# Route counts moved ahead of the head roots, the last residual moved from TensorE to a transfer and an add, and a fused attention and mixer kernel's first tiles reordered

## The chip, the cores and the metric

The kernel runs as one launch on the 8 cores of one Trainium2 chip. Each core handles 64 of the 512 positions of each of the 4 rows; nothing is exchanged between cores. The metric is the device time of the slowest core in microseconds, here the median of three runs. The engines are TensorE (PE), VectorE (DVE), ScalarE (ACT), GpSimd (POOL) and SyncE (SP, which issues transfers). Each has its own instruction queue, in order, and they wait for each other through semaphores.

## The reference

```python
x = x + xattn(layernorm(x), ctx)      # x, ctx: (4, 512, 512)
x = x + ffn(layernorm(x), ...)

def xattn(inp, w):                    # both quantised to fp8 by the global maximum
    return einsum('bmk,bkn->bmn', fp8_qdq(inp), fp8_qdq(w))

def ffn(x, ...):                      # the sequence axis is the 4 rows: l = 4, batch = 512
    x = silu(x_prev * conv_w[:, 0] + x * conv_w[:, 1])      # x_prev: the row before
    q, k, v, g = silu(x @ Wq), x @ Wk, x @ Wv, x @ Wg       # 16 heads; q and k rotated
    scores = softmax(einsum('bhld,hdr->bhlr', v, router_w)) # 2 routes
    onehot = one_hot(argmax(scores))
    norm = 1 / cumsum(onehot, over l)                       # where it is above 0
    qk = (q * scores * onehot * norm) . (k * onehot), causal, * HDK ** -0.5
    o = per-head layernorm(qk @ v)
    return (silu(g) * o) @ Wout
```

## The kernel before, in words

A core's 256 own tokens are two tiles of 128: tile 0 holds rows (positions in the mixer's sense) l = 0 and 1, tile 1 holds l = 2 and 3, 64 tokens each. In the second half of the kernel a position l is spread over 128 partitions: its 64 tokens with the first half of the channels, and the same 64 tokens with the second half. All orders are written out by hand, one list of calls for each engine.

The first 45 us, which the diff leaves alone, load all of x and ctx, find both maxima, and quantise. ctx becomes three fp8 tensors: `ctx_z` (ScalarE), `ctx_a` (VectorE, L526) and `ctx_c`, a clip of `ctx_a` (VectorE, L532). `attend(t, "z" | "a" | "c")` on TensorE (L876) multiplies tile t with each of them into `ps_x[t]`. Then:

- `add_x1(t)` (VectorE, L551 to L555) adds the product to x and takes the moments; `root(t)` (GpSimd, L731) takes the inverse root; `normalise(t)` (VectorE, L559) applies it; `turn(t)` (TensorE, L886) transposes the tile.
- `tap_here`, `tap_ahead` (ScalarE, L317, L325) and `conv(t)` (VectorE, L570, L576) form the convolution over positions; `conv_silu(t)` (ScalarE, L332) gives `y`.
- `project_qk(l)`, `project_v(l)`, `project_g(l)` (TensorE, all L894) multiply `y` with the weights; `take_qk`, `take_v` (L345), `take_gate` (ScalarE) drain the banks. `centre_wv` (TensorE, L859) and `take_wv` (ScalarE, L311) prepare the v weights; each projection of v needs all eight pieces.
- `winners(t)` (GpSimd, L785 to L796) compares the routes of pairs of positions (`same`) and counts equal ones (`count`). `dots(t)` and `coefficients(t)` (VectorE, L601 to L614 and L621 to L626) use them; `weigh(l)` (VectorE, L636 to L645) forms `o`.
- `square_o(l)` (ScalarE, L362), `variance(l)` (VectorE, L651), `head_root(l)` (GpSimd, L779) give the per-head scale; `gated` (VectorE, L658) and `gate(l)` (VectorE, L663) form `z`.
- `turn_z(l)` (TensorE, L927), `take_z(l)` (ScalarE, L367), `project_out()` for l = 0 and 1 (TensorE, L936) and `project_late(l)` for l = 2 and 3 (TensorE, L942) multiply with Wout. `residual(l)` (TensorE, also L942) adds x1 of tile 1 into the late banks by a product with the identity. `finish()` (VectorE, L670) and `finish_late(l)` (ScalarE, L372) write `res`, and SP sends it out.

`keep_warm(n)` (TensorE, L822) is n products with an identity whose result nobody reads. `link` makes an engine wait for its own last instruction.

Of the kernel before, what the change touches and what calls it, by code (L numbers as in the profile page):

```python
# [11 lines left out]
def xattn_ffn_kernel(nc: bass.Bass, x, ctx, mask, w_qk, w_v_turned, w_g, w_o, c_consts, out):  # L12
# [32 lines left out]
    with ExitStack() as es:  # L45
# [45 lines left out]
        same, dot, coef = (sb(n, [P, PAIRS, HALF_H]) for n in ("same", "dot", "coef"))  # L91
        osq = sb("osq", [P, L, HALF_H, HDV + 1])
# [79 lines left out]
        s_store = sem("s_store")  # L172
# [17 lines left out]
        s_z, s_Z, s_ze, s_E, s_out, s_outL = sem("s_z"), sem("s_Z"), sem("s_ze"), sem("s_E"), sem("s_out"), sem("s_outL")  # L190
# [4 lines left out]
        def _(sp):  # L195
# [22 lines left out]
            sp.dma_start(Wo[:, :, :], w_o).then_inc(s_wo, 16)  # L218
            sp.wait_ge(s_out, 1)
            sp.dma_start(out[0], res[:, 0, :]).then_inc(s_store, 16)  # L220
            for l in (2, 3):
                sp.wait_ge(s_outL, l - 1)
                at = slice((l - 2) * HALF_V, (l - 1) * HALF_V)
                sp.dma_start(out[1, :, at], res[:, 1, at]).then_inc(s_store, 16)
# [3 lines left out]
        def _(act):  # L228
# [140 lines left out]
            def finish_late(l):  # L369

                act.wait_ge(s_E, l)
                nc.scalar.activation(res[:, 1, (l - 2) * HALF_V:(l - 1) * HALF_V], ps_last[l][:, 0:HALF_V],  # L372
                                     ACT.Copy).then_inc(s_outL, 1)

# [11 lines left out]
            nc.scalar.activation(silu_warm[:, :], mhalf[:, 0:1], ACT.Silu)  # L386
# [3 lines left out]
            take_wv(5)  # L390
            tap_here(0, range(K))
# [4 lines left out]
            tap_ahead(0, range(K))  # L396
            tap_here(1, range(0, K // 2))
# [27 lines left out]

        @block.vector
        def _(dve):
# [9 lines left out]
            nc.vector.memset(count[:, 0, :], 1.0)  # L437
            nc.vector.memset(osq[:, :, :, HDV:], LN_EPS)
# [232 lines left out]

            link(round_up(0))
# [28 lines left out]
            rotate(1)  # L701
            variance(0)
            link(dots(1))
# [3 lines left out]
            gated(0, 2)  # L707
            variance(2)
            gate(0)
            gate(1)  # L710
            weigh(3)
            gated(2, 1)
            variance(3)
# [3 lines left out]
            finish()  # L717

        @block.gpsimd
        def _(pool):  # L720
# [60 lines left out]
            def winners(t):  # L781

                here, at = tile(t), tile_pairs(t)
                pool.wait_ge(s_ve, 2 * t + 2)
                link(nc.gpsimd.tensor_scalar(routes(sign, here), v_routes(here), 0.0, -0.5, ALU.is_lt, ALU.add))  # L785
                for l in range(2 * t, 2 * t + 2):
                    ins = nc.gpsimd.tensor_tensor(same[:, pairs(l), :], sign[:, 0:l + 1, :],
                                                  sign[:, l:l + 1, :].broadcast_to([P, l + 1, HALF_H]), ALU.mult)
                link(ins)
                link(nc.gpsimd.tensor_scalar(same[:, at, :], same[:, at, :], 2.0, 0.5, ALU.mult, ALU.add))  # L790
# [272 lines left out]
```

## Time and profile before

| what | value |
|---|---|
| device time, median of 3 runs | 98.31 us (98.22 to 98.73) |
| the profiled execution's own time | 99.2 us |
| span of its slowest core (core 1) | 97.2 us |
| spans of the other cores | 92.8 to 96.0 us |
| TensorE matmul busy, core 1 | 68.3 us (70%) |
| VectorE busy | 64.5 us (66%) |
| ScalarE busy | 51.2 us (53%) |
| GpSimd busy | 24.1 us (25%) |
| share of the chain that ended last | VectorE 42%, TensorE 32%, DMA 11%, issue 5%, GpSimd 5%, ScalarE 2% |

The span runs from the first to the last instruction of one core; 2.0 us of the execution's time lie outside it. Busy shares are averages over stages with different limits. A timeline row gives the start, the length, the engine, the source line, the operation with output and inputs, the number of merged instructions, and in brackets how long the engine sat idle before and who released it.

### The profile page before, as it was taken

The numbers are of one execution on the slowest core, as the hardware profiler recorded it, in microseconds if no ns is written. First come the engines' busy times: TensorE is split into PE (matmuls) and PEld (weight loads), VectorE is DVE, ScalarE is ACT, GpSimd is POOL, SyncE is SP. The second block draws the span as 40 slices with busy tenths as digits, with TensorE's granted clock in tenths as the row PEclk, the third lists the DMA queues.
The fourth block names the chain that finished last, engine by engine and source line by source line (L and its number), as shares of the span: only waits on it lengthen the run. The fifth ranks groups of instructions, "written<-read, shape, count | busy, mean of one in ns | idle before, by whom it ended". The sixth has DMA issues, their size and how long they took to land.

```text
span 97.2 us, 1285 instructions; the slowest of 8 cores (92.8 to 97.2 us)
## 1 busy us (share of the span) xinstructions
PE 68.3 (70%) x430; PEld 35.9 (37%) x430; DVE 64.5 (66%) x131; ACT 51.2 (53%) x124; POOL 24.1 (25%) x52
## 2 busy tenths in 40 slices
PE   0059000079993699889969998999999700999990
PEld 0021000023430335544636675666666300632650
DVE  1008199999999995999999872358684079961200
ACT  2375559699960049999994654761262002410321
POOL 0059003840045060000050020050056811552000
PEclk9999999999999669999999999999999995559999
DMA  2998999999999999920000000000000000000211
GB/s 46 328 270 246 329 320 329 330 362 349 350 257 383 310 307 314 320 94 10 0 0 0 0 0 7 0 0 0 0 7 0 0 0 0 0 0 0 108 54 54
DMA packets 3607, 13.32 MB, mean 137 GB/s; under 512 B 401, under 2 KB 785, under 8 KB 3089
## 3 DMA queue, kind: packets, MB, share of 16 engines
q1 hardware_dynamic: 3456, 13.11, 41.7%
q10 hardware_dynamic: 146, 0.15, 0.5%
q8 instruction: 3, 0.05, 0.2%
q14 instruction: 2, 0.02, 0.1%
HBM read 12.73 MB, written 0.52 MB: 136 GB/s over the span
## 4 chain that ended last, share of the span: by engine, by line
DVE 42%; PE 32%; DMA 11%; issue 5%; POOL 5%; ACT 2%; SPq 1%; DVEq 0%
PE bank L894 13%; DMA X<-in_x 11%; DVE xmax L444 9%; PE bank L942 6%; DVE cmax L453 5%; PE bank L822 5%; PE bank L936 4%; DVE ctx_a L526 4%; DVE ctx_c L532 4%; DVE bst L461 3%; POOL hroot L779 2%; PE bank L927 2%; DVE val L508 1%; DVE hvar L651 1%; POOL ln L731 1%
## 5 line engine op out<-in xcount | busy, mean ns | idle before, releaser
L822 PE MATMUL bank<-ident 128*128 128x512 bf16 x66 | 20.1, 455 | 10.6 <-DMA craw<-in_ctx 10.6
L822 PEld LDWEIGHTS bank<-ident 128*128 128x128 bf16 x66 | 7.3, 114 | 22.7 <-issue 19.0
L779 POOL TENSOR_TENSOR hroot<-hvar,mhalf 128x8 f32<-128x8 f32 x4 | 7.1, 1769 | 13.2 <-DVE hvar L651 13.2
L461 DVE BATCH_NORM_STATS2 bst<-X 128x6 f32<-128x512 f32 x6 | 3.8, 683 | 8.7 <-DMA X<-in_x 8.7
L263 ACT ACTIVATE squares<-X,nmean 128x512 f32<-128x512 f32 x12 | 8.3, 711 | 2.0 <-DVE nmean L467 1.9
L453 DVE TENSOR_REDUCE cmax<-craw 128x1 f32<-128x1024 f32 (+1 forms) x9 | 9.4, 1088 | 0.0
L295 ACT ACTIVATE ctx_z<-craw,sc 128x2048 fp8e4<-128x2048 f32 x4 | 8.0, 2008 | 0.1
L814 PE MATMUL bank<-mask_row,ones 1*64 1x512 f32 x8 | 3.7, 1064 | 5.8 <-DMA mask_row<-in_mask 5.8
L894 PE MATMUL bank<-Wvc,y 128*64 128x264 f32 x64 | 7.7, 386 | 0.0
L894 PE MATMUL bank<-Wqk,y 128*64 128x256 f32 x64 | 7.5, 382 | 0.0
L249 ACT ACTIVATE val<-X 128x512 f32<-128x512 f32 x8 | 5.0, 620 | 4.4 <-DMA X<-in_x 4.3
L894 PE MATMUL bank<-Wg,y 128*64 128x256 f32 x64 | 7.2, 379 | 0.0
L444 DVE TENSOR_REDUCE xmax<-squares 128x2 f32<-128x1024 f32 x6 | 7.1, 1209 | 0.0
L731 POOL TENSOR_TENSOR ln<-ln,mhalf 128x1 f32<-128x1 f32 x2 | 1.8, 914 | 20.0 <-DVE ln L555 20.0
L927 PE MATMUL bank<-consts,craw 128*128 128x128 f32 x8 | 1.9, 354 | 5.5 <-DVE craw L663 5.5
L526 DVE TENSOR_SCALAR ctx_a<-craw,sc 128x1024 fp8e4<-128x1024 f32 x8 | 5.7, 746 | 0.0
L362 ACT ACTIVATE osq<-craw 128x256 f32<-128x256 f32 x4 | 1.5, 412 | 7.9 <-DVE craw L645 7.9
L894 PEld LDWEIGHTS bank<-Wvc,y 128*64 128x64 f32 x64 | 4.8, 137 | 2.3
L894 PEld LDWEIGHTS bank<-Wqk,y 128*64 128x64 f32 x64 | 4.6, 137 | 2.4 <-issue 0.5
L894 PEld LDWEIGHTS bank<-Wg,y 128*64 128x64 f32 x64 | 4.6, 137 | 2.4
L287 ACT ACTIVATE val<-X,nb,rs 128x512 f32<-128x512 f32 x2 | 1.6, 806 | 6.9 <-POOL nb L771 6.9
L859 PE MATMUL bank<-centre,X 128*128 128x132 f32 x32 | 5.3, 292 | 0.0
(122 smaller groups left out, 125.6 us busy)
## 6 DMA issues: line engine op xcount, KB each, us to landing
X<-in_x SPq DMA_DIRECT2D x8, 512.0 KB, 11.6
craw<-in_ctx SPq DMA_DIRECT2D x7, 512.0 KB, 18.1
X<-in_w_v_turned SPq DMA_DIRECT2D x1, 1024.0 KB, 7.4
Wqk<-in_w_qk SPq DMA_DIRECT2D x1, 1024.0 KB, 10.6
Wg<-in_w_g SPq DMA_DIRECT2D x1, 1024.0 KB, 13.0
Wo<-in_w_o SPq DMA_DIRECT2D x1, 1024.0 KB, 15.3
craw<-in_ctx SPq DMA_DIRECT2D x2, 256.0 KB, 17.4
out_rows<-squares SPq DMA_DIRECT2D x1, 256.0 KB, 2.0
```

What stands on the lines that cost most here:

```text
L249: ins = nc.scalar.activation(val[:, i, :], X[:, c * PARTS + i, :], ACT.Identity, accum_out=rsum[:, c * PARTS + i:c * PARTS + i + 1])
L263: ins = nc.scalar.activation(square_bufs[c % 3][:, i, :], X[:, c * PARTS + i, :], ACT.Square, bias=nmean[:, at], accum_out=None if c in VE ...
L295: nc.scalar.activation(ctx_z[:, l, :], craw[:, l, :], ACT.Identity, scale=sc[:, 0:1], saturate=True).then_inc(s_ctx_z, 1)
L444: nc.vector.tensor_reduce(xmax[:, c * PARTS:(c + 1) * PARTS], square_bufs[c % 3], AX, ALU.max).then_inc(s_xmax, 1)
L453: return nc.vector.tensor_reduce(cmax[:, h:h + 1], craw[:, min(h // 2, L - 1), at], AX, ALU.max, apply_absolute_value=True)
L461: ins = nc.vector.bn_stats(bst[:, i, :], X[:, c * PARTS + i, :])
L526: nc.vector.tensor_scalar(ctx_a[:, l, at], craw[:, l, at], sc[:, 0:1], 0.5, ALU.mult, ALU.mult, saturate=False).then_inc(s_ctx_a[l], 1)
L779: nc.gpsimd.tensor_tensor(hroot[:, l, :], hvar[:, l, :], mhalf[:, :], ALU.pow).then_inc(s_hroot, 1)
L822: nc.tensor.matmul(bank_[:, :].rearrange("p (k n) -> p k n", k=K), ident16[:, :], ident16[:, :].unsqueeze(1).broadcast_to([P, K, P]), star ...
L859: ins = nc.tensor.matmul(ps_wv[half][:, j * n:(j + 1) * n], Wv_turned[:, b, k * P:(k + 1) * P], centre[:, b, :], start=True, stop=True)
L894: ins = nc.tensor.matmul(ps[half * TOK:(half + 1) * TOK, :], y[:, l // 2, k, side(l)], w(k, half), start=k == 0, stop=k == K - 1)
L942: ins = nc.tensor.matmul(ps_last[l][half * TOK:(half + 1) * TOK, 0:HALF_V], stationary, moving[:, half * HALF_V:(half + 1) * HALF_V], star ...
```

## The change

No arithmetic of the result changes except where the residual of tile 1 is added. Six things are edited.

1. `winners(t)`, one call for two positions that waits for both their v, becomes `winner(l)`, one call for each position that waits for that position's v. All four calls stand ahead of all four `head_root` calls on GpSimd; before, `head_root(0)` and `head_root(1)` stood ahead of `winners(1)`. `same` of position 0 is set to 1 once at the start.
2. `residual(l)` is gone. SP copies the four half tiles of x1 of tile 1 into `x1_half` (64 partitions by 1 KB each), after a wait for both tiles' moments, and `finish_late(l)` moves from ScalarE (a copy) to VectorE (an add of `x1_half` and the bank).
3. VectorE: `ctx_a_round(2, 1)` and `ctx_c_round(2)` come ahead of `normalise(0)`, and `conv(0)` ahead of `ctx_c_round(3)`; `normalise(1)` ahead of `rotate(0)`; `dots(1)` ahead of `variance(0)`; `gate(0)` ahead of `variance(2)`; `variance(3)` ahead of `gated(2, 1)`.
4. TensorE: `turn_own(1)` ahead of `centre_wv(3)`, the `centre_wv` pieces and the dummy products redistributed; `project_qk(0)` ahead of `attend(1, "c")`; `project_qk(1)` ahead of `turn(1)`; three dummy products behind `project_g(3)`; `project_late(2)` ahead of `turn_z(3)`, with dummy products on both sides of it.
5. ScalarE: the table load for Silu later, `take_v(0)` ahead of the taps of tile 1, `take_qk(1)` ahead of `conv_silu(1)`, `square_o(0)`, `square_o(1)` and `take_gate(2)` moved, `finish_late` gone.
6. SP waits on one semaphore for all three stores.

The diff, cut to its core:

```diff
@@ SP @@
+            sp.wait_ge(s_var2, OWN)
+            for l in range(2):
+                for half in range(2):
+                    sp.dma_start(x1_half[half * TOK:(half + 1) * TOK, l, :],
+                                 x1[side(l), 1, half * HALF_V:(half + 1) * HALF_V]).then_inc(s_x1_half, 16)
             sp.wait_ge(s_out, 1)
...
@@ ScalarE order @@
             take_own(1)
-            nc.scalar.activation(silu_warm[:, :], mhalf[:, 0:1], ACT.Silu)
             take_wv(4)
             act.wait_ge(s_xqs, 1)
             scale_late()
             take_wv(5)
+            nc.scalar.activation(silu_warm[:, :], mhalf[:, 0:1], ACT.Silu)
             tap_here(0, range(K))
...
             tap_ahead(0, range(K))
+            take_v(0)
             tap_here(1, range(0, K // 2))
             tap_ahead(1, range(0, K // 2))
             tap_here(1, range(K // 2, K))
             tap_ahead(1, range(K // 2, K))
-            take_v(0)
+            take_qk(1)
             conv_silu(1)
             take_v(1)
-            take_qk(1)
             probabilities(0)
             take_gate(0)
             take_qk(2)
+            square_o(0)
             take_qk(3)
             take_v(2)
-            square_o(0)
-            square_o(1)
             take_v(3)
             probabilities(1)
+            square_o(1)
             take_gate(1)
             square_o(2)
-            take_gate(2)
             take_z(0)
             take_z(1)
+            take_gate(2)
+            square_o(3)
             take_gate(3)
-            square_o(3)
             take_z(2)
             take_z(3)
-            finish_late(2)
-            finish_late(3)
@@ VectorE @@
-                dve.wait_ge(s_same, t + 1)
+                dve.wait_ge(s_same, 2 * t + 1)
...
+            def finish_late(l):
+                dve.wait_ge(s_E, l)
+                dve.wait_ge(s_x1_half, 64)
+                nc.vector.tensor_tensor(res[:, 1, (l - 2) * HALF_V:(l - 1) * HALF_V], x1_half[:, l - 2, :],
+                                        ps_last[l][:, 0:HALF_V], ALU.add).then_inc(s_out, 1)
...
             add_x1(0)
+            ctx_a_round(2, 1)
+            ctx_c_round(2)
+            normalise(0)
             ctx_a_round(3, 0)
-            ctx_a_round(2, 1)
-            normalise(0)
             ctx_a_round(3, 1)
-            ctx_c_round(2)
+            conv(0)
             ctx_c_round(3)
-            conv(0)
             add_x1(1)
+            normalise(1)
             rotate(0)
-            normalise(1)
             conv(1)
@@ GpSimd @@
+            def winner(l):
+                at = slice(l, l + 1)
+                pool.wait_ge(s_ve, l + 1)
+                link(nc.gpsimd.tensor_scalar(routes(sign, at), v_routes(at), 0.0, -0.5, ALU.is_lt, ALU.add))
+                if l:
+                    first, n = pairs(l).start, l + 1
+                    link(nc.gpsimd.tensor_tensor(same[:, pairs(l), :], sign[:, 0:n, :],
+                                                 sign[:, at, :].broadcast_to([P, n, HALF_H]), ALU.mult))
+                    link(nc.gpsimd.tensor_scalar(same[:, pairs(l), :], same[:, pairs(l), :], 2.0, 0.5, ALU.mult, ALU.add))
                     ins = nc.gpsimd.tensor_tensor(count[:, l, :], same[:, first, :], same[:, first + 1, :], ALU.add)
+                    for m in range(2, n):
                         link(ins)
                         ins = nc.gpsimd.tensor_tensor(count[:, l, :], count[:, l, :], same[:, first + m, :], ALU.add)
+                    ins.then_inc(s_same, 1)
...
-            winners(0)
+            winner(0)
+            winner(1)
+            winner(2)
+            winner(3)
             head_root(0)
             head_root(1)
-            winners(1)
             head_root(2)
             head_root(3)
@@ TensorE order @@
             attend(0, "c")
+            turn_own(1)
             centre_wv(3)
-            turn_own(1)
             centre_wv(4)
-            keep_warm(4)
+            keep_warm(2)
+            centre_wv(5)
             attend(1, "z", first=True)
-            centre_wv(5)
+            centre_wv(6)
+            keep_warm(2)
+            centre_wv(7)
+            turn(0)
             keep_warm(1)
-            turn(0)
             attend(1, "a")
-            centre_wv(6)
-            centre_wv(7)
+            project_qk(0)
             attend(1, "c")
-            project_qk(0)
             project_v(0)
+            project_qk(1)
             turn(1)
-            project_qk(1)
             project_v(1)
...
             project_g(3)
+            keep_warm(3, ps_late)
             turn_z(0)
             turn_z(1)
-            residual(2)
-            residual(3)
             project_out()
             keep_warm(1, ps_late)
             turn_z(2)
             keep_warm(2, ps_late)
+            project_late(2)
+            keep_warm(1, ps_late)
             turn_z(3)
-            project_late(2)
+            keep_warm(2, ps_late)
             project_late(3)
```

## Rows read from the trace of the kernel before

**Rows 1.** Spans and granted clocks of the cores; core 1 is the profiled page
```profile
core 1: 97.2 us, clock 0.947
```

**Rows 2.** Chain that ended last, core 1: start us, length us, what
```profile
74.21 1.65 POOL hroot L779
...
78.05 0.21 POOL count L796
...
81.02 0.70 DVE craw L658
...
83.67 1.90 PE bank L942 x8
85.57 4.25 PE bank L936 x16
...
91.01 3.63 PE bank L942 x32
94.66 0.38 ACT squares L372
```

**Rows 3.** Timeline of TensorE, core 1, 44 to 98 us: start, length, instructions
```profile
53.95 1.05 PE L876 MATMUL bank<-ctx_c,xqT 128*64 128x512 fp8e4 x8
54.88 1.95 PE L894 MATMUL bank<-Wqk,y 128*64 128x256 f32 x16
...
58.87 0.66 PE L886 MATMUL bank<-consts,xn 128*128 128x128 f32 x4 [0.26 <-DVE xn L559]
...
64.74 3.62 PE L894 MATMUL bank<-Wqk,y 128*64 128x256 f32 x32
...
71.75 5.35 PE L894 MATMUL bank<-Wg,y 128*64 128x256 f32 x48
82.55 1.12 PE L927 MATMUL bank<-consts,craw 128*128 128x128 f32 x4 [5.45 <-DVE craw L663]
```

**Rows 4.** Timeline of VectorE, core 1, same stretch
```profile
48.94 1.41 DVE L526 TENSOR_SCALAR ctx_a<-craw,sc 128x1024 fp8e4<-128x1024 f32 x2
...
51.54 2.35 DVE L532 TENSOR_SCALAR ctx_c<-ctx_a 128x2048 fp8e4<-128x2048 fp8e4 x2
...
55.05 0.75 DVE L551 SCALAR_TENSOR_TENSOR x<-bank,sc,xm 128x512 f32<-128x512 f32 x1 [0.38 <-PE bank L876]
...
78.28 0.22 DVE L621 TENSOR_TENSOR dot<-dot,same 128x56 f32<-128x56 f32 x1 [4.15 <-POOL count L796]
...
82.08 0.76 DVE L663 TENSOR_TENSOR craw<-craw,hroot 128x256 f32<-128x256 f32 x2
...
88.07 0.43 DVE L663 TENSOR_TENSOR craw<-craw,hroot 128x256 f32<-128x256 f32 x1 [1.26 <-POOL hroot L779]
```

**Rows 5.** Timeline of ScalarE, core 1, same stretch
```profile
51.71 1.14 ACT L317 ACTIVATE cv<-bank,consts 128x128 f32<-128x128 f32 x4 [0.63 <-PE bank L886]
...
61.63 0.87 ACT L332 ACTIVATE y<-cv 128x256 f32<-128x256 f32 x2
...
71.97 0.39 ACT L345 ACTIVATE craw<-bank 128x264 f32<-128x264 f32 x1 [0.78 <-PE bank L894]
```

**Rows 6.** Timeline of GpSimd, core 1, same stretch
```profile
49.10 1.28 POOL L731 TENSOR_TENSOR ln<-ln,mhalf 128x1 f32<-128x1 f32 x1 [13.35 <-DVE ln L555]
57.01 0.55 POOL L731 TENSOR_TENSOR ln<-ln,mhalf 128x1 f32<-128x1 f32 x1 [6.63 <-DVE ln L555]
```

**Rows 7.** TensorE in stretches of one us, core 1: length, busy, granted clock
```profile
80.00:81.00 1.00, 0.00 (x0) 0.63 0.00 0
...
87.00:88.00 1.00, 1.00 (x8) 0.96 0.00 0
```

**Rows 8.** Timeline of TensorE on core 4
```profile
81.75 3.73 PE L936 MATMUL bank<-Wo,squares 128*64 128x512 f32 x16
```

**Rows 9.** Timeline of TensorE, core 1, early stage
```profile
32.41 0.77 PE L830 MATMUL bank<-consts,rmax 128*128 128x128 f32 x2 [2.50 <-DVE rmax L493]
```

**Rows 10.** Timeline of TensorE, core 3, early stage
```profile
31.65 0.49 PE L830 MATMUL bank<-consts,rmax 128*128 128x128 f32 x2 [1.45 <-DVE rmax L493]
```

More of the change, by code:

```diff
@@ L91, in xattn_ffn_kernel @@
         same, dot, coef = (sb(n, [P, PAIRS, HALF_H]) for n in ("same", "dot", "coef"))
+        x1_half = sb("x1_half", [P, 2, HALF_V])
         osq = sb("osq", [P, L, HALF_H, HDV + 1])
@@ L171, in xattn_ffn_kernel @@
         s_wqk, s_wvt, s_wg, s_wo = sem("s_wqk"), sem("s_wvt"), sem("s_wg"), sem("s_wo")
-        s_store = sem("s_store")
+        s_x1_half, s_store = sem("s_x1_half"), sem("s_store")
         s_dve, s_act, s_pool = sem("s_dve"), sem("s_act"), sem("s_pool")
@@ L189, in xattn_ffn_kernel @@
         s_prob, s_o, s_osq, s_hvar, s_hroot = sem("s_prob"), sem("s_o"), sem("s_osq"), sem("s_hvar"), sem("s_hroot")
[L190 removed]
+        s_z, s_Z, s_ze, s_E, s_out = sem("s_z"), sem("s_Z"), sem("s_ze"), sem("s_E"), sem("s_out")
         block = es.enter_context(nc.Block())
@@ L221, in _ @@
             for l in (2, 3):
-                sp.wait_ge(s_outL, l - 1)
+                sp.wait_ge(s_out, l)
                 at = slice((l - 2) * HALF_V, (l - 1) * HALF_V)
@@ L437, in _ @@
             nc.vector.memset(count[:, 0, :], 1.0)
+            nc.vector.memset(same[:, 0, :], 1.0)
             nc.vector.memset(osq[:, :, :, HDV:], LN_EPS)
@@ L701, in _ @@
             rotate(1)
+            link(dots(1))
             variance(0)
-            link(dots(1))
             variance(1)
@@ L707, in _ @@
             gated(0, 2)
+            gate(0)
             variance(2)
-            gate(0)
             gate(1)
             weigh(3)
+            variance(3)
             gated(2, 1)
-            variance(3)
             gate(2)
@@ L717, in _ @@
             finish()
+            finish_late(2)
+            finish_late(3)
         @block.gpsimd
@@ L779, in head_root @@
                 nc.gpsimd.tensor_tensor(hroot[:, l, :], hvar[:, l, :], mhalf[:, :], ALU.pow).then_inc(s_hroot, 1)
[L781 to L790, printed above, removed]
-                for l in range(max(1, 2 * t), 2 * t + 2):
-                    first = pairs(l).start
+            def winner(l):
[7 more added lines that the diff above has]
+                    link(nc.gpsimd.tensor_scalar(same[:, pairs(l), :], same[:, pairs(l), :], 2.0, 0.5, ALU.mult, ALU.add))
                     ins = nc.gpsimd.tensor_tensor(count[:, l, :], same[:, first, :], same[:, first + 1, :], ALU.add)
-                    for m in range(2, l + 1):
+                    for m in range(2, n):
                         link(ins)
                         ins = nc.gpsimd.tensor_tensor(count[:, l, :], count[:, l, :], same[:, first + m, :], ALU.add)
-                ins.then_inc(s_same, 1)
+                    ins.then_inc(s_same, 1)
             root(0)
             root(1)
-            winners(0)
+            winner(0)
+            winner(1)
+            winner(2)
+            winner(3)
             head_root(0)
             head_root(1)
-            winners(1)
             head_root(2)
@@ L938, in project_out @@
                 ins.then_inc(s_E, 1)
-            def halves_of(l, stationary, moving, start=False, stop=False):
-                for half in range(2):
-                    ins = nc.tensor.matmul(ps_last[l][half * TOK:(half + 1) * TOK, 0:HALF_V], stationary,
-                                           moving[:, half * HALF_V:(half + 1) * HALF_V], start=start, stop=stop)
-                return ins
-            def residual(l):
-                pe.wait_ge(s_ge, l)
-                halves_of(l, ident[:, side(l)], x1[:, 1, :], start=True)
             def project_late(l):
                 pe.wait_ge(s_ze, l + 1)
+                pe.wait_ge(s_ge, l)
                 for b in range(K):
-                    ins = halves_of(l, zT[:, l, b % 2, b // 2 * TOK:(b // 2 + 1) * TOK], Wo[:, b, :], stop=b == K - 1)
+                    for half in range(2):
+                        ins = nc.tensor.matmul(ps_last[l][half * TOK:(half + 1) * TOK, 0:HALF_V],
+                                               zT[:, l, b % 2, b // 2 * TOK:(b // 2 + 1) * TOK],
+                                               Wo[:, b, half * HALF_V:(half + 1) * HALF_V], start=b == 0, stop=b == K - 1)
                 ins.then_inc(s_E, 1)
```

4 lines of the change are left out of this document (removed).

## The prediction, made before the changed kernel was run

> **What bounds the kernel now.** I read the list of cores first. Core 1 sets the time of the profiled execution: a span of 97.2 us [rows 1], with 2.0 us around it in a time of 99.2 us, which is 0.9 us above the median of 98.31 us. I work in core 1's times and carry the difference over to the median at the end.
>
> The chain that ended last comes next, from 74 us on [rows 2]. GpSimd computes a head root until 75.86, then its route comparisons and counts until 78.26; only then does VectorE weigh tile 1. At 81.02 it multiplies with the gate, at 83.67 TensorE adds residuals, and project_out and the late projections follow until 94.64. The timeline of TensorE shows the price: the last gate projection ends at 77.10, and TensorE stands idle for 5.45 us until z(0) arrives [rows 3]. The timeline of VectorE shows that it was idle too, 4.15 us, ended by the last count [rows 4]. The clock pays as well: in that idle time the grant falls from full (2.4 GHz) to half (1.2 GHz), it is a mean of 0.63 between 80 and 81 us, and it is full again only between 87 and 88 us [rows 7]. Ahead of this, TensorE works without a gap from the transposes of tile 1 at 58.87 to 77.10 [rows 3]. So there are two things to compute: whether that block ends at another time, and how soon z(0) follows it.
>
> **Part 1: the reordered first tiles.** VectorE used to start ctx_a(3, 0) and ctx_a(2, 1) at 48.94 and normalise(0) behind them, at about 50.4. Now one ctx_a (half of 1.41 us) and one clip (half of 2.35) stand there [rows 4], so that normalise(0) can't start before 50.9. root(0) on GpSimd must also be through. In this trace it takes 1.28 us beside the two ctx_a and ends 0.03 us behind them, while the same instruction for tile 1, with VectorE all but idle, takes 0.55 [rows 6]. I read that as GpSimd held up by VectorE, so I let root(0) end with the clip, at 51.0, and normalise(0) start at 51.07, 0.65 late. The bounds are 50.9 (no hold) and 51.5 (root(0) runs its 0.55 us after the clip), so this step carries -0.2 to +0.4.
>
> The Trainium skill (SBUF — State Buffer, section "SBUF: two separate sides") says that VectorE and GpSimd share a pair of ports as an exclusive lock: a VectorE instruction in a two-port mode, once started, blocks GpSimd to its end. The 1.28 against 0.55 us agrees. By that rule root(0) either slips between the two instructions and delays the clip, or waits and runs after it; both put normalise(0) at about 51.5 and the total at 93.5 instead of 93.1 us.
>
> The taps of tile 0 started at 51.71 and took 1.14 us [rows 5]. They now start at 52.36 and end at 53.5. conv(0) no longer stands behind both clips: its first half (estimate 0.45 us, like half of a silu of 0.87 us [rows 5]) and the first half of the silu (0.43 us), with two waits, put y of tile 0 at 54.6. project_qk(0) started at 54.88 because attend(1, "c") ran ahead of it until then, 0.93 us from 53.95 [rows 3]. It now starts at 54.6.
>
> From there to project_qk(2) TensorE had 9.86 us: 5.87 from 58.87 to 64.74, two projections of 1.76 each (one third of 5.35 is 1.78 [rows 3]), and about 0.47 of waiting ahead of the transposes. Now the wait is gone and attend(1, "c") lies inside: 5.87 + 3.52 + 0.93 = 10.32 us. project_qk(2) starts at 54.62 + 10.32 = 64.94, that is 0.2 later than before. Nothing is won here, as the pause moves to the place ahead of project_qk(0).
>
> The edit has a cost on the other tile. attend(1, "c") now ends at 57.4, so that add_x1(1) starts at 57.5 and not 55.05 [rows 4]. normalise(1) wins back 0.6 us by no longer standing behind rotate(0). It is ready at 60.6, just ahead of TensorE, which comes to turn(1) at 60.85. All behind turn(1) (taps, conv(1), silu) is 2.0 us late, so y of tile 1, complete at 62.50 before [rows 5], comes at 64.6, take_qk(1) in front of it counted. project_qk(2) wants it at 64.94. The cover is only 0.3 us; what exceeds it is paid in full.
>
> The moved table load falls into ScalarE's wait for turn(0). Positions 0 and 1 come later in VectorE's queue by under 1 us, which is hidden in its wait for project_qk(3).
>
> **Part 2: the counts.** The drain of v(3) starts at 71.97 + 0.2 and takes 0.39 us [rows 5], until 72.56. The old winners(1) took from 75.86 to 78.26 for nine instructions [rows 2], 0.267 us each; winner(3) has six of them, 1.6 us and a wait, so it ends at 74.3. winner(2) runs during the projection of v(3) and is hidden. coefficients(1) starts at 74.4 instead of 78.28. VectorE had finished its other work at 74.14, just ahead of the head root at 74.21 [rows 2]; square_o(1) now runs behind v(3)'s drain and its probabilities, which puts variance(1) at about 74.2, level with the counts. So about 3.9 us is won, give or take 0.3.
>
> From there to gated(0, 2) 2.74 us pass, and it takes 0.70 [rows 2, 4]: 77.85. gate(0) follows at once and z(0) is there at 78.3, z(1) at 79.0 behind variance(2). In the old queue the gates came 1.06 us after gated [rows 2, 4]. The head roots, now behind the counts, run from 74.3 at 1.65 [rows 2] to 1.9 us each and end at 76.0 and at 77.6 to 78.1, ahead of gates at 77.9 and 78.6. That cover is 0.5 us at least for the second.
>
> **Part 3: from the gates to project_out.** TensorE ends the gate projections at 77.3 and the three dummies at 77.95 (estimate 0.22 each), so turn_z(0) starts at 78.35 and turn_z(1) at 79.05. A transposed pair takes about 0.4 us at full clock (two pairs took 1.12 at half [rows 3]), the drain 0.38 like the copy of the same size [rows 2], the waits 0.1. project_out starts at 79.9. Before, it started at 85.57, behind residuals that took 1.90 us at half clock and outlasted the drains [rows 2]. It took 4.25 us on core 1 [rows 2], and 3.7 on core 4, whose clock was full by then [rows 8]. At full clock it ends at 83.6 instead of 89.82: 6.2 us won.
>
> **Part 4: the tail.** Each late position now runs in turn: one dummy 0.22, turn_z 0.4, drain and waits 0.48, sixteen products 1.81 (half of 3.63 [rows 2]); twice that is 5.8 us. Before, from 89.82 to 94.64, it was 4.8 us. 1.0 us is given back. The last product ends at 89.4, against 94.64. z(2) and z(3) are in time: from gate(1), at 82.84, to the last gate's end, at 88.50, there were 5.66 us [rows 4]; from 79.0 that is 84.7, and turn_z(3) is due at 86.7. The add on VectorE replaces a copy of 0.38 us; a row of its kind and size on VectorE takes 0.43 [rows 4], so 0.05 is lost, and the store stays. The four transfers of x1 go out at about 59.5, when SP has nothing queued but stores of 25 us later. Their landing is hidden unless it takes over 25 us.
>
> **The sum**: +0.2 (first tiles), -3.9 (counts), then -2.0 more up to project_out's start (gates at once, no residual ahead), -0.5 for its clock, +1.0 for the tail, +0.05 for the add: **-5.2 us**. Span 92.0, execution 94.0, and from the median 98.31 - 5.2 = **93.1 us**. A core with the clock already full in project_out wins 0.6 less. The likeliest case's own range is 92.4 to 94.2.
>
> **The rivals.**
>
> *The clock falls all the same* (12%). Between the dummies' end at 77.95 and project_out at 79.9 TensorE only transposes twice; of 1.95 us some 1.15 is idle, in pieces of up to 0.45. An early idle time of 2.50 us on core 1 was followed by half clock [rows 9], one of 1.45 on core 3 by none [rows 10]. Half clock for as long as before (82.55 to 87) would cost 2.2 us: 95.3. The Trainium skill (TensorE: Matmul & The Clock Gate, section "Part 4: PE-mode transpose") says that transposes don't count as busy for the gate; then the whole 1.95 us would be idle. That is still under 2.50.
>
> *y of tile 1 is late* (8%): its chain has 0.3 us of cover and ten handovers; 1.3 us more would give 94.1.
>
> *GpSimd is held up in the head roots* (5%) by VectorE's weighing, as root(0) was [rows 6], so that gate(1) waits: up to 2.2 us, 95.3. Against it speaks that the roots' longest here is 1.9 us.
>
> *Slower than before* (3%): the clock falls ahead of project_out and does not come back. Then project_out costs 3.7 us more, the two late projections 3.6, transposes and dummies 1: 93.1 + 8.3 = 101.4. It decides once more than 10.4 us of work from 79 us on run at half clock; before, it was 4.5.
>
> *No change* (2%): another core or stage carries the maximum. The same idle time of 5.45 us stands in front of the tail on core 1 [rows 3], and nothing downstream hides it, so I see little for it.
>
> The forecast itself gets 70%. The range of 92.3 to 95.3 holds it, the late y, and most of the two cases at 95.3. A change within 0.5% is about what a measurement of this kernel can't tell from none: faster 0.95, within 0.02, slower 0.03.
>
> **What would show it.** VectorE's wait for the last count shrinks from 4.15 us to near none; TensorE's wait for z from 5.45 to under 1; the granted clock stays full from 77 us on; project_out lasts 3.7 us; a pause of about 0.5 us appears ahead of project_qk(0), and none ahead of project_qk(2). Wrong would be a pause ahead of project_qk(2) (late y), gates waiting for head roots, or half clock in project_out.

## The result, and the profile after

The changed kernel runs in 94.03 us, the median of four runs (92.88 to 95.26), against 98.27 us (97.15 to 98.73), the kernel before with a fourth run: a ratio of 0.9501, with a 95% interval of 0.9349 to 0.9652. The ratio leaves out the executions that took over 1.5% longer than the fastest of their kernel, two of the changed kernel's four and one of the four before, which is why it shows more than the medians do. The profiled execution took 92.88 us. In the list of cores the slowest is now (span, granted clock):

```profile
core 3: 91.1 us, clock 1.000
```

The other seven have spans of 89.7 to 91.0 us and a mean of 1.000 too, where core 1 of the kernel before had a mean of 0.947 [rows 1]. The chain that ended last, on core 3, in its second half (start, length, what; project_out is now L945, the late projections L955):

```profile
72.70 0.21 POOL count L803
...
78.54 3.65 PE bank L945 x16
...
83.21 1.95 PE bank L955 x16
...
86.17 1.97 PE bank L955 x16
```

The head root is gone from ahead of the counts [rows 2]. The first part of the span, in which the inputs load, takes another time on every core and in every run (41.5 to 45.2 us before, 42.2 to 43.6 us after). So all further times are laid against one event at its end: the start of the rounding of tile 1 on VectorE (L508). From there the cores of one run agree to 0.1 us as long as their clocks do. Here is its row of core 1 before; that of core 3 after stands below.

```profile
45.15 0.69 DVE L508 SCALAR_TENSOR_TENSOR val<-mag,val 128x512 f32<-128x512 bf16 x1
```

TensorE, ScalarE, VectorE and GpSimd of the changed kernel, core 3, in four timelines that answer to [rows 3 to 6]:

```profile
52.97 1.95 PE L903 MATMUL bank<-Wqk,y 128*64 128x256 f32 x16 [0.51 <-ACT y L339]
...
59.22 0.66 PE L895 MATMUL bank<-consts,xn 128*128 128x128 f32 x4
...
63.36 3.62 PE L903 MATMUL bank<-Wqk,y 128*64 128x256 f32 x32
...
70.38 5.35 PE L903 MATMUL bank<-Wg,y 128*64 128x256 f32 x48
75.66 0.82 PE L831 MATMUL bank<-ident 128*128 128x512 bf16 x3
76.87 0.44 PE L936 MATMUL bank<-consts,craw 128*128 128x128 f32 x2 [0.39 <-DVE craw L663]
77.54 0.44 PE L936 MATMUL bank<-consts,craw 128*128 128x128 f32 x2 [0.23 <-DVE craw L663]
78.54 3.65 PE L945 MATMUL bank<-Wo,squares 128*64 128x512 f32 x16 [0.56 <-ACT squares L374]
```

```profile
62.02 0.82 ACT L339 ACTIVATE y<-cv 128x256 f32<-128x256 f32 x2
...
70.59 0.39 ACT L352 ACTIVATE craw<-bank 128x264 f32<-128x264 f32 x1 [1.39 <-PE bank L903]
```

```profile
43.56 0.69 DVE L508 SCALAR_TENSOR_TENSOR val<-mag,val 128x512 f32<-128x512 bf16 x1
...
48.13 1.23 DVE L532 TENSOR_SCALAR ctx_c<-ctx_a 128x2048 fp8e4<-128x2048 fp8e4 x1
49.43 0.55 DVE L559 TENSOR_SCALAR xn<-x,mv,ln 128x512 f32<-128x512 f32 x1
...
72.93 0.22 DVE L621 TENSOR_TENSOR dot<-dot,same 128x56 f32<-128x56 f32 x1 [0.44 <-POOL count L803]
...
76.39 0.43 DVE L663 TENSOR_TENSOR craw<-craw,hroot 128x256 f32<-128x256 f32 x1
```

```profile
47.52 1.88 POOL L740 TENSOR_TENSOR ln<-ln,mhalf 128x1 f32<-128x1 f32 x1 [13.39 <-DVE ln L555]
...
69.29 0.61 POOL L794 TENSOR_SCALAR sign<-craw 128x8 f32<-128x8 f32 x1 [4.89 <-ACT craw L352]
...
71.18 0.24 POOL L794 TENSOR_SCALAR sign<-craw 128x8 f32<-128x8 f32 x1
...
72.86 3.48 POOL L788 TENSOR_TENSOR hroot<-hvar,mhalf 128x8 f32<-128x8 f32 x2
```

On TensorE the reader is to see the new pause of 0.51 us ahead of project_qk(0), and the pause of 5.45 us [rows 3] shrink to 0.39 and 0.23 us; on VectorE the wait for the last count shrink from 4.15 us [rows 4] to 0.44, ended by L803, the count's new line; on GpSimd both head roots behind the last sign comparison. In microseconds from the start of that rounding:

| event | before, core 1 | after, core 3 | change | forecast |
|---|---|---|---|---|
| last gate projection ends | 31.95 | 32.17 | +0.22 | +0.2 |
| coefficients(1) starts | 33.13 | 29.37 | -3.76 | -3.9 |
| z(0) reaches TensorE | 37.40 | 33.31 | -4.09 | -4.2 |
| project_out starts | 40.42 | 34.98 | -5.44 | -5.7 |
| project_out ends | 44.67 | 38.63 | -6.04 | -6.2 |
| last product ends | 49.49 | 44.58 | -4.91 | -5.2 |
| span ends | 52.05 | 47.54 | -4.51 | -5.2 |

The two times of project_out before are those of the chain [rows 2], which lets it start where the residuals end; its own row on the timeline starts 0.2 us sooner, at 40.21. On cores whose clock was full again in project_out the change is smaller: the span of core 4 ended at 51.26 before and at 47.49 after.

### The profile page after: what moved, and what is told of

It reads as the page before. It is cut to its first block, busy times and chain, and to the rows that moved or that the text cites. A ratio compares the mean times of both kernels' runs of the same rounds, so it can differ in the third digit from the quotient of the medians.

```text
span 91.1 us, 1292 instructions; the slowest of 8 cores (89.7 to 91.1 us)
## 1 busy us (share of the span) xinstructions
PE 65.5 (72%) x428; PEld 34.5 (38%) x428; DVE 64.4 (71%) x134; ACT 50.2 (55%) x122; POOL 25.6 (28%) x54
## 4 chain that ended last, share of the span: by engine, by line
PE 29%; DVE 21%; DMA 18%; ACT 10%; SPq 7%; POOL 7%; issue 5%; DVEq 0%
DMA X<-in_x 18%; PE bank L903 16%; SPq L199 5%; PE bank L955 4%; PE bank L945 4%; DVE ctx_a L526 4%; SPq L205 3%; DVE cmax L453 3%; POOL ln L740 2%; ACT val L294 2%; ACT squares L270 2%; PE bank L831 2%; DVE val L508 2%; ACT val L256 1%; DVE ctx_c L532 1%
## 5 line engine op out<-in xcount | busy, mean ns | idle before, releaser
L740 POOL TENSOR_TENSOR ln<-ln,mhalf 128x1 f32<-128x1 f32 x2 | 2.4, 1214 | 21.8 <-DVE ln L555 21.8
L374 ACT ACTIVATE squares<-bank 128x256 f32<-128x256 f32 x4 | 1.5, 384 | 6.2 <-PE bank L936 6.2
L532 DVE TENSOR_SCALAR ctx_c<-ctx_a 128x2048 fp8e4<-128x2048 fp8e4 x4 | 4.8, 1220 | 0.0
L868 PEld LDWEIGHTS bank<-centre,X 128*128 128x128 f32 x32 | 4.4, 190 | 1.2 <-issue 0.4
```

What stands on the lines that cost most here:

```text
L532: nc.vector.tensor_scalar(ctx_c[:, l, :], ctx_a[:, l, :], HW_MAX / 2, -HW_MAX / 2, ALU.min, ALU.max, saturate=False).then_inc(s_ctx_c, 1)
L868: ins = nc.tensor.matmul(ps_wv[half][:, j * n:(j + 1) * n], Wv_turned[:, b, k * P:(k + 1) * P], centre[:, b, :], start=True, stop=True)
```

## The experiments

Twelve more runs followed, one of them the kernel before again. Ratios are against the kernel before on the same chip; "one" is a single execution, without a ratio. The two columns to the right are profile times from the start of the rounding of tile 1, the range over the cores. Within one run and at the same clock the last product ends at the same time on all cores to 0.1 us (0.22 in counts_dummies), and the span to 0.2 (0.4), so they resolve far more than the ratios.

| run | median us | ratio (interval) | last product ends | span ends |
|---|---|---|---|---|
| before, profile again | 97.9 (one) | | 48.77 to 49.94 | 51.35 to 52.56 |
| the change | 94.03 | 0.9501 (0.9349 to 0.9652) | 44.56 to 44.58 | 47.46 to 47.56 |
| counts_only | 93.59 | 0.9474 (0.9419 to 0.9528) | 43.57 to 44.47 | 46.43 to 47.33 |
| roots_first | 102.22 | 1.0327 (1.0252 to 1.0402) | 51.71 to 53.11 | 54.60 to 56.05 |
| pe_residual | 95.37 | 0.9649 (0.9589 to 0.9710) | 45.18 to 46.05 | 48.03 to 49.00 |
| old_first | 94.67 | 0.9547 (0.9464 to 0.9630) | 44.35 to 44.38 | 47.25 to 47.35 |
| turn_ahead | 93.36 | 0.9523 (0.9478 to 0.9569) | 43.60 to 43.63 | 46.53 to 46.65 |
| split_tail | 92.99 | 0.9493 (0.9392 to 0.9594) | 43.63 to 43.65 | 46.54 to 46.64 |
| no_dummies | 95.49 | 0.9614 (0.9565 to 0.9664) | 44.57 to 46.28 | 47.45 to 49.23 |
| old_first_ahead | 92.84 | 0.9438 (0.9366 to 0.9510) | 43.38 to 43.42 | 46.27 to 46.47 |
| counts_dummies | 93.22 | 0.9502 (0.9435 to 0.9569) | 43.37 to 43.59 | 46.24 to 46.64 |
| clip_behind | 94.31 (one) | | 44.13 to 44.15 | 47.01 to 47.17 |
| rotate_first | 93.69 (one) | | 44.56 to 44.58 | 47.50 to 47.56 |

**counts_only.** The kernel before, with the new `winner(l)` and this order on GpSimd:

```diff
-            winners(0)
+            winner(0)
+            winner(1)
+            winner(2)
+            winner(3)
             head_root(0)
             head_root(1)
-            winners(1)
```

> The kernel before with one edit alone: the counts position by position and ahead of all head roots; everything else (first tiles, residual on TensorE, tail, no dummies behind the last gate projection) as before. My theory, by the sum on record: coefficients(1) starts 3.9 us sooner, z(0) comes 1.4 us after the last gate projection, the clock stays full, project_out starts near 80.1 in the profiled core's times and the old tail (turn_z(3) ahead of both late projections) gives nothing back, so 92.3 to 93.1 us: as fast as the whole change or up to 0.7 us faster. Rival A, the first tiles, the dummies and the residual carry a good part of the gain: 94.5 us or more. Rival B, the dummies are what keeps the clock: half clock appears in project_out and the time is 94.5 to 95.5 us.

One edit of six gives the whole gain: 0.9474 against 0.9501, and where the clock is full its last product ends 1.0 us sooner than in the changed kernel (43.57 against 44.56). Rival A is ruled out. The edit has two parts, the split into one call for each position and the place ahead of the roots; no run has the unsplit `winners(1)` ahead of the roots, so what the split is worth by itself is not shown. The wait for the last count on VectorE of core 4, and TensorE (turn_z, residual, project_out, late):

```profile
72.63 0.22 DVE L622 TENSOR_TENSOR dot<-dot,same 128x56 f32<-128x56 f32 x1 [0.27 <-POOL count L795]
```

```profile
76.91 0.78 PE L928 MATMUL bank<-consts,craw 128*128 128x128 f32 x4 [1.59 <-DVE craw L664]
77.61 1.08 PE L943 MATMUL bank<-x,consts 128*64 128x256 f32 x8
78.53 3.60 PE L937 MATMUL bank<-Wo,squares 128*64 128x512 f32 x16
...
83.27 3.67 PE L943 MATMUL bank<-Wo,squares 128*64 128x256 f32 x32
```

The residuals now run at full clock, fit behind the drains of z, and project_out starts 35.18 us after the rounding, 0.2 us later than in the changed kernel. From coefficients(1) to z(0) 4.27 us pass, as before the change, against 3.94 in the changed kernel: with gate(0) ahead of variance(2), z(0) comes 0.33 us sooner behind the same coefficients. Rival B did not show, as the clock was full in project_out on all cores. But on cores 2 and 3 the late projections took longer, 4.43 against 3.67 us:

```profile
84.41 4.43 PE L943 MATMUL bank<-Wo,squares 128*64 128x256 f32 x32
```

The stretches of one us on core 3 (length, busy, granted clock) show a third value of the clock, 0.81:

```profile
83.00:84.00 1.00, 1.00 (x7) 0.90 0.00 0
84.00:85.00 1.00, 1.00 (x9) 0.81 0.00 0
```

**roots_first.** The changed kernel, with the first two head roots ahead of the last two positions' counts again:

```diff
             winner(1)
+            head_root(0)
+            head_root(1)
             winner(2)
             winner(3)
-            head_root(0)
-            head_root(1)
```

> The changed kernel with one thing undone: the counts of positions 2 and 3 stand behind head_root(0) and head_root(1) again. My theory: the two roots take 3.5 us from about 72.1 in the changed kernel's times and the counts 3.3 us more, so coefficients(1) starts near 78.8 and not at 72.9; the time rises by 5.5 to 7.5 us (the clock may fall again), 98.5 to 101 us, slower than the kernel before, since the changed VectorE order has also made the first variances later. Rival, the gain comes from the rest of the change: under 95 us.

It is slower than the kernel before, and its 102.22 us lie above the expected 98.5 to 101. GpSimd of core 3, and VectorE's wait:

```profile
72.75 3.28 POOL L788 TENSOR_TENSOR hroot<-hvar,mhalf 128x8 f32<-128x8 f32 x2 [7.73 <-DVE hvar L651]
76.02 0.25 POOL L794 TENSOR_SCALAR sign<-craw 128x8 f32<-128x8 f32 x1
```

```profile
79.16 0.22 DVE L621 TENSOR_TENSOR dot<-dot,same 128x56 f32<-128x56 f32 x1 [6.04 <-POOL count L803]
```

Two roots take 3.28 us, the counts follow, and VectorE idles for 6.04 us. coefficients(1) starts 34.97 us after the rounding, 5.6 us later than in the changed kernel (5.9 were expected), and project_out took 4.9 to 6.3 us, in part at half clock: 1.3 to 2.7 us more than at full clock, on top of the wait. coefficients(1) is also 1.84 us later than in the kernel before. Its first head root could start there 26.34 us after the rounding, and here only at 28.56, as the changed VectorE order puts the variances behind dots(1). The row before, on core 1:

```profile
71.49 1.91 POOL L779 TENSOR_TENSOR hroot<-hvar,mhalf 128x8 f32<-128x8 f32 x1 [6.22 <-DVE hvar L651]
```

With all else as in the changed kernel, the order on GpSimd decides whether the whole gains or loses.

**pe_residual.** `residual(2)` and `residual(3)` ahead of project_out, `finish_late` as a copy on ScalarE, no transfers of x1.

```diff
             turn_z(1)
+            residual(2)
+            residual(3)
             project_out()
```

> The changed kernel with the residual of tile 1 added on TensorE ahead of project_out and the late results copied by ScalarE, as before; no transfers of x1. My theory: the residual of position 3 waits for take_gate(2), which the changed ScalarE order puts behind take_z(1), so project_out starts 0.4 to 0.8 us later; the copy on ScalarE is no slower than the add; 93.4 to 94.0 us. Rival, the residual hides behind the drains and costs nothing: 92.6 to 93.2 us. Second rival, the residual was dear only at half clock and the add on VectorE is dearer at the end: 0.3 us faster than the changed kernel.

Where the clock is full the last product ends 0.61 us later than in the changed kernel and the span 0.57, inside the expected 0.4 to 0.8. TensorE and ScalarE of core 4:

```profile
77.13 0.65 PE L944 MATMUL bank<-x,consts 128*64 128x256 f32 x4
77.94 0.65 PE L944 MATMUL bank<-x,consts 128*64 128x256 f32 x4 [0.17 <-ACT craw L359]
78.43 3.60 PE L938 MATMUL bank<-Wo,squares 128*64 128x512 f32 x16
```

```profile
77.51 0.38 ACT L359 ACTIVATE craw<-bank 128x256 f32<-128x256 f32 x1
```

residual(3) starts 0.05 us after take_gate(2) ends at 77.89, and project_out behind it. So what the transfer saves here is a wait that the changed order on ScalarE made; in counts_only, with take_gate(2) ahead of take_z(0), the residuals hide behind the drains. On cores 2 and 3 of the profile the late projections ran at 0.81 again. The median of 95.37 us lies above the expected 93.4 to 94.0, and this does not explain it alone: an execution with a mean clock of 0.995 or more on every core took 95.19 us. By time the expectation missed; by the profile it held.

**old_first.** The first tiles in the old order on TensorE, ScalarE and VectorE; all the rest as changed.

```diff
-            project_qk(0)
             attend(1, "c")
+            project_qk(0)
             project_v(0)
-            project_qk(1)
             turn(1)
+            project_qk(1)
```

> The changed kernel with the first tiles in the old order on all three engines (attend(1, c) ahead of project_qk(0), clips behind normalise(0), table load early); counts, residual and tail as changed. My theory: the last gate projection ends 0.2 us sooner and the time is the same or 0.2 us less, 92.7 to 93.2 us. Rival, the reordering carries part of the gain: 94 us or more.

The last gate projection ends at 31.95 again and the last product 0.2 us sooner than in the changed kernel, as expected. The median of 94.67 us lies above the expected range, where the rival had it; the ratio's interval includes the changed kernel's ratio, and one core of the profile began the rounding at 45.5 us, late from the loading of inputs. By time alone this run decides nothing; by the profile the reordering costs 0.2 us.

**turn_ahead.** The tail as before, without residuals:

```diff
+            turn_z(3)
             project_late(2)
-            keep_warm(1, ps_late)
-            turn_z(3)
-            keep_warm(2, ps_late)
             project_late(3)
```

> The changed kernel with turn_z(3) put ahead of project_late(2) again and the dummies around it gone, so that both late projections run in one piece. My theory: the tail from project_out's end to the last product falls from 5.9 us to 5.0 or 5.1 us (z(3) is there 0.8 us after project_out's end, then 0.22 us for the transposes and 3.63 us of products behind a drain), so 0.7 to 0.9 us faster than the changed kernel. Rival: the clock or the drain of z(3) takes it back, and the time is that of the changed kernel.

The late projections run in one piece of 3.67 us, 1.3 us behind project_out's end, and the last product ends 0.95 us sooner than in the changed kernel, a little more than expected. The ratio can't show it: its interval is 0.9 us wide, and that of the change 3 us.

**split_tail.** The old first tiles, and turn_z(3) in the middle of project_late(2):

```diff
-            project_late(2)
-            keep_warm(1, ps_late)
+            project_late(2, range(K // 2))
             turn_z(3)
-            keep_warm(2, ps_late)
+            project_late(2, range(K // 2, K))
             project_late(3)
```

> Meant to beat both kernels: the changed kernel with the first tiles in the old order and turn_z(3) in the middle of project_late(2), no dummies there. My theory: the last product ends 43.2 us after the rounding of tile 1 begins, against 44.57 in the changed kernel, 44.35 with the old first tiles and 43.58 with the counts alone; 1.3 to 1.4 us faster than the changed kernel and 0.3 to 0.4 us faster than the counts alone. Rival: writing the transposes of z(3) between two parts of an accumulation stalls TensorE, and the gain is under 0.7 us.

```profile
83.07 1.08 PE L955 MATMUL bank<-Wo,squares 128*64 128x256 f32 x8
84.08 0.44 PE L936 MATMUL bank<-consts,craw 128*128 128x128 f32 x2
84.45 2.81 PE L955 MATMUL bank<-Wo,squares 128*64 128x256 f32 x24
```

43.64 instead of the 43.2 expected, no better than turn_ahead. The products take their 0.9 us for eight, but 1.01 us pass until the transposes start and 0.37 more until the products go on: the interruption costs 0.48 us, where 0.22 were in my sum. The rival was right that the interruption stalls TensorE; the gain of 0.93 us over the changed kernel lies between its bound of 0.7 and the 1.3 of the theory.

**no_dummies.** The changed kernel without the line `keep_warm(3, ps_late)` behind the last gate projection.

> The changed kernel without the three dummy products behind the last gate projection. My theory: TensorE then idles about 1.1 us and 0.2 us ahead of the z transposes, which is under the 1.45 us that left the clock alone; same time within 0.2 us and full clock in project_out. Rival (the clock falls all the same): half clock appears in project_out on some cores, which makes it 0.5 to 2.2 us longer.

My theory missed and the rival was right. TensorE of core 1, and its clock (length, busy, granted clock):

```profile
77.80 0.44 PE L936 MATMUL bank<-consts,craw 128*128 128x128 f32 x2 [1.15 <-DVE craw L663]
78.47 0.44 PE L936 MATMUL bank<-consts,craw 128*128 128x128 f32 x2 [0.23 <-DVE craw L663]
79.47 5.35 PE L945 MATMUL bank<-Wo,squares 128*64 128x512 f32 x16 [0.56 <-ACT squares L374]
```

```profile
79.00:80.00 1.00, 0.53 (x2) 0.88 0.00 0
80.00:81.00 1.00, 1.00 (x5) 0.50 0.00 0
...
83.00:84.00 1.00, 1.00 (x6) 0.92 0.00 0
```

On four cores of eight the clock fell to half around the start of project_out, which took up to 5.35 us instead of 3.65; the span's end moved by 1.5 to 1.7 us. The longest pause in a piece is only 1.15 us, under the 1.45 that left the clock alone [rows 10]. But from the end of the gate projections to project_out it is 2.83 us (35.00 less 32.17) with two pairs of transposes inside; a pause of 2.50 us was followed by half clock on core 1 [rows 9]. The same 2.83 us left the clock alone on the four other cores, so this stretch lies where it can go either way. With the dummies it never fell there: in all nine profiles that have them behind the gates and no long wait for z, project_out took 3.60 to 3.65 us on all 72 cores. counts_only has a longer single pause, 1.59 us, and no dummies, but only 2.3 us until the residuals, and kept its clock on all eight cores; so the longest single pause does not decide it.

**before_again.** The kernel before, unchanged.

> The kernel before, unchanged, for one more profile beside the others. In all kernels tried so far the span ends 2.9 us after the last product, in the first profile of the kernel before 2.5 to 2.6 us. If the difference belongs to the change of the counts, this profile shows 2.5 us again; if it belongs to the run, 2.9 us. The idle time ahead of the z transposes should again be 5.45 us on every core, and the clock should fall again ahead of the residuals.

The pause was 5.45 us again, project_out started at the same 40.2, and the clock fell on every core. The span ended 2.5 to 2.7 us behind the last product, against 2.8 to 3.1 us in all other runs. So these 0.35 us come with the new calls of the counts, the one edit that all other kernels share. The last stores land in the same 1.7 us; the waits of SP show the queue of TensorE at the closing line with 0.2 us before and 0.5 after. What makes it longer stays open.

**old_first_ahead.** old_first and turn_ahead together.

> Meant to beat both kernels: the changed kernel with the first tiles in the old order and turn_z(3) ahead of both late projections, dummies behind the last gate projection kept. My theory: the two gains add, 0.2 us and 0.95 us, since they lie in different stages; the last product ends 43.4 us after the rounding of tile 1 begins, against 44.57 in the changed kernel; 1.0 to 1.2 us faster than the changed kernel. Rival: turn_z(3) waits for z(3), whose time comes from VectorE and GpSimd, and the 0.2 us are lost there; 0.95 us at most.

The two gains add to the tenth: 43.40. It is the best of the timed kernels, 0.9438 against 0.9501 for the change, with overlapping intervals; by the profile it ends 1.2 us sooner than the changed kernel.

**counts_dummies.** counts_only with `keep_warm(3, ps_late)` behind the last gate projection.

> The counts alone, with three dummy products behind the last gate projection. Theory: without dummies the changed kernel lost its clock on four cores of eight; the counts alone did not in its profile, since the residuals follow the z transposes, but its idle time of 1.6 us ahead of them is longer. With dummies the clock stays full on all cores and nothing else moves: the last product ends 43.6 us after the rounding of tile 1 begins; time as with the counts alone or up to 0.5 us less. Rival: the dummies delay the z transposes by up to 0.6 us.

The last product ends where it did in counts_only at full clock (43.59), on two cores at 43.37, and no core lost its clock in the tail. The dummies cost nothing, since z arrives 1.6 us after the projections. But counts_only had kept its clock in the tail too, so this run does not show that they gain anything there.

**clip_behind.** The changed kernel with the clip of position 2 behind normalise(0):

```diff
             ctx_a_round(2, 1)
-            ctx_c_round(2)
             normalise(0)
+            ctx_c_round(2)
             ctx_a_round(3, 0)
```

> The changed kernel with the clip of position 2 behind normalise(0) on VectorE. root(0) on GpSimd took 1.88 us in the changed kernel and ended 0.04 us behind the clip. Theory (VectorE holds GpSimd up): with one ctx_a rounding of 0.74 us beside it, root(0) ends at the earliest right behind that rounding, 0.6 to 0.8 us, or 1.1 to 1.3 us if it only starts its work then; normalise(0) moves forward by 0.7 to 1.2 us. Rival (the root simply takes 1.3 to 1.9 us for the first tile): root(0) stays above 1.28 us. The last gate projection ends 0.2 to 0.3 us sooner at most, since TensorE comes free for turn(0) only then.

GpSimd and VectorE of core 3:

```profile
46.76 1.00 POOL L740 TENSOR_TENSOR ln<-ln,mhalf 128x1 f32<-128x1 f32 x1 [13.37 <-DVE ln L555]
```

```profile
46.60 0.74 DVE L526 TENSOR_SCALAR ctx_a<-craw,sc 128x1024 fp8e4<-128x1024 f32 x1
47.80 0.55 DVE L559 TENSOR_SCALAR xn<-x,mv,ln 128x512 f32<-128x512 f32 x1 [0.45 <-POOL ln L740]
48.26 1.22 DVE L532 TENSOR_SCALAR ctx_c<-ctx_a 128x2048 fp8e4<-128x2048 fp8e4 x1
```

The same root now takes 1.00 us and not 1.88, with nothing moved but VectorE's clip: it is VectorE's work that holds it up, and the rival falls. It starts 0.16 us into the rounding and ends 0.42 us behind it, not right behind it; its 1.00 us lies between the two sizes that I had given. The last gate projection ends 0.44 us sooner than in the changed kernel and 0.22 us sooner than before the change (31.73 against 31.95), more than I expected. With the clip out of the root's way the new first tiles do win something. I did not run this together with turn_ahead.

**rotate_first.** The changed kernel with rotate(0) ahead of normalise(1) again.

> The changed kernel with rotate(0) ahead of normalise(1) on VectorE again, which makes tile 1 about 0.8 us later. Theory (the cover on tile 1 is thin): the normalised tile was ready 0.3 us ahead of TensorE, so turn(1) and all behind it start 0.5 us later and the last gate projection ends 0.5 us later. Rival (there is more cover than that): the last gate projection ends where it did, 32.2 us after the rounding of tile 1 begins.

```profile
58.14 0.43 DVE L586 TENSOR_TENSOR X<-craw,angles 128x256 f32<-128x256 f32 x1
58.60 0.36 DVE L594 TENSOR_TENSOR craw<-X 128x64 f32<-128x64 f32 x2
59.08 0.55 DVE L559 TENSOR_SCALAR xn<-x,mv,ln 128x512 f32<-128x512 f32 x1
```

The last gate projection ended where it did. But the run does not test the cover: rotate(0) takes 0.8 us from 58.14 and fits into the time in which VectorE waits for root(1) (0.66 us, ended by L740 in the changed kernel), so tile 1 came only 0.2 us later. That the cover is above 0.2 us is all it shows.

## Why the prediction was right, and where its steps were off

**The main step held.** That the counts behind two head roots set the start of tile 1's weighing, and that VectorE would start 3.9 us sooner, was right to 0.15 us; counts_only shows that this edit alone makes the gain, and roots_first that the order on GpSimd undoes it. The missing tenth lies in winner(2), which I called hidden: its sign comparison took 0.61 us while VectorE ran products of two inputs, against 0.24 in winner(3), and it ran until 71.2, 0.2 us past v(3)'s drain at 70.98.

**The first tiles held**: +0.22 us against +0.2. root(0) ended 0.04 us behind the clip, as I had read it from the trace before, and normalise(0) started 5.87 us after the rounding, where the sum had 5.92. The rule of the Trainium skill (SBUF — State Buffer, section "SBUF: two separate sides") agrees that GpSimd was held, as 1.88, 1.28 and 1.00 us in three orders show, but the 93.5 us that I worked out with it, on a root that needs its full 0.55 us after the clip, did not follow: it fits only if the root works while the clip runs and merely its last access waits. That reading is argued, not shown. y of tile 1 was complete at 62.84 (the row of L339 on ScalarE), 0.5 us ahead of project_qk(2) at 63.36; I had 0.3.

**From the gates to project_out** the size was -5.44 instead of -5.7 us: z(0) came 0.1 us later than in the sum, and from z(0) to project_out 1.67 us passed and not 1.55. (The sum lists +0.2 for the first tiles beside -3.9 for the counts, which has it inside already; the -2.0 behind it makes up for this, and the total is as it should be.) The reason that I gave for a part of it was off. "No residual ahead" is worth nothing in itself: at full clock the residuals hide (counts_only), and it took the whole change's order on ScalarE to make them cost 0.6 us. What was won there is the clock, for 1.90 us of residuals and for project_out.

**The clock** stayed full on all cores of the profile as forecast, and project_out took 3.65 us. (In two of the three other executions one core had a mean of 0.98; no trace tells where. In turn_ahead such a mean came from a fall at 32 to 36 us, far ahead of the tail.) But I gave the case in which it falls 12% without saying what held it off. no_dummies shows that the three dummies did: without them it fell on four cores. I had judged by two sizes, the pause in a piece (up to 0.45 us) and the whole low stretch (1.95 us); no_dummies and counts_only speak against the first and fit the second. The Trainium skill (TensorE: Matmul & The Clock Gate, section "Part 4: PE-mode transpose") says that work in transpose mode does not count as busy in the same way; the trace agrees in so far as the clock fell across a stretch of 2.83 us in which transposes were the only work, with no pause in it over 1.15 us.

**The tail** gave back 1.1 us (5.95 against 4.82) where I had 1.0; turn_ahead takes 0.95 of it back. **The end** is the term that I missed: 0.35 to 0.4 us more between the last product and the end of the span, where I had 0.05. It is in no step of the prediction, and its cause stays open.

Together these make the -5.2 us of the sum -4.5 on a core with core 1's history, and -3.8 on cores whose clock had come back sooner. The median of 94.03 us lies 0.9 us above the forecast of 93.1 and inside its range; the two fastest executions, 92.88 and 93.13 us, lie at it. That is luck in part. The span of the profile's slowest core fell by 6.1 us, from 97.2 to 91.1, and 1.6 us of this is the rounding's earlier start (43.56 and not 45.15), which the same kernel varies by as much from core to core; only 4.5 us lie in the stages that the sum is about, 0.7 less than it has. The step table, not the total, is where it can be checked.

## What to carry to other kernels

In a queue kept by hand, look for short work that many wait for behind long work that nobody needs yet: here 2.4 us of comparisons and counts stood behind two roots of 1.91 and 1.65 us, on an engine 25% busy, and this one edit was worth as much as the whole change. Judge each other edit against that one alone: the first tiles cost 0.2 us and the tail 1.0, the residual's removal only mended a wait that another edit made, and VectorE's order around the first gate won 0.33. The best kernel here (old_first_ahead) leaves out the two that cost. And a few dummy products in a low stretch of TensorE were cheap insurance here, even where no single pause looked long.

## What the runs showed of the hardware that was not expected

- The granted clock showed a third value. On cores 2 and 3 of counts_only and pe_residual it was 0.81 in the late projections, which took 4.43 us for 3.67 in counts_only. The Trainium skill (TensorE: Matmul & The Clock Gate, section "Seeing it yourself") tells of a peak-current limit that takes a whole die to 13/16 (0.81) of the clock once three of its cores run dense matmuls; the value agrees, while the traces show two cores of the die at it and cores 0 and 1 at full clock.
- A GpSimd instruction of 0.55 us takes 1.00, 1.28 or 1.88 us depending on which VectorE instructions run beside it.
- Two transposes put into the middle of project_late(2) cost 0.26 us beyond their own 0.22 (split_tail). What of it is the change from products on 64 columns to full ones and back was not separated.
